# Attention of a transformer layer: all weighing of a step moved into the second round of its step

### What is the reference?

```python
qkv = jnp.einsum('bsd,dhf->bshf', x, w_qkv) + b_qkv
q, k, v = jnp.split(qkv, 3, axis=-1)          # q and k are then rotated (rope)
scores = jnp.einsum('bhqd,bhkd->bhqk', q, k) / jnp.sqrt(jnp.float32(f))
scores = scores + alibi[None]
scores = jnp.where(causal == 0, -1000000000.0, scores)
weights = jax.nn.softmax(scores, axis=-1)
attn = jnp.einsum('bhqk,bhkd->bhqd', weights, v).transpose(0, 2, 1, 3)
```

### What does the change do?

`weigh` loses its round argument. It is called once per step, in round 1, and goes over all key tiles of the long tile and then of the short tile. Round 0 on TensorE is left with scores and transposes. As the long tile's first 8 transposed blocks of a step are now read after those of the next step have been written, `pt` gets two places for them, by the parity of the step (`pt_place`). `row_min` is indexed by parity of the step and kind of tile in place of the tile. The orders of ScalarE and VectorE are not changed.

```diff
-        pt = [sb("long_pt", [P, 2, NT, P]), sb("short_pt", [P, 2, STEPS, P])]
+        pt = [sb("long_pt", [P, 2, NT + STEPS, P]), sb("short_pt", [P, 2, STEPS, P])]
...
-        row_min = sb("row_min", [P, NT, 2, NT // 4])
+        row_min = sb("row_min", [P, 2, 2, 2, NT // 4])
...
+        def pt_place(step, kind, k):
+
+            if kind:
+                return k
+            return k + STEPS if k >= STEPS else k + step % 2 * STEPS
...
-            def weigh(step, r):
+            def weigh(step):
                 n = of_pair(step)
                 done = set()
-                for e in reversed(round_groups(step, r)):
+                for e in reversed(round_groups(step, 0) + round_groups(step, 1)):
                     if by_act(e) not in done:
                         done.add(by_act(e))
                         wait_copied(pe, e)
-                if r == 0:
-                    if step % STEPS == 0:
-                        pe.wait_ge(v_loaded[n % 2], (n // 2 + 1) * 16)
-                    if steps(step - 1):
-
-                        pe.wait_ge(normed, step)
-                cut = 4 * CUT_GROUPS
-                long, short = (query_tile(step, kind) for kind in range(2))
-                for kind, t, tiles in ([(0, long, range(0, cut))], [(0, long, range(cut, long + 1)),
-                                                                    (1, short, range(0, short + 1))])[r]:
-                    for k in tiles:
+                if step % STEPS == 0:
+                    pe.wait_ge(v_loaded[n % 2], (n // 2 + 1) * 16)
+                if steps(step - 1):
+
+                    pe.wait_ge(normed, step)
+                for kind in range(2):
+                    t = query_tile(step, kind)
+                    for k in range(t + 1):
                         for head in range(2):
                             d = slice(head * DH, (head + 1) * DH)
-                            last = pe.matmul(ps_v[d, kind, :], v[:, n % 2, k, d], pt[kind][:, head, k, :],
+                            last = pe.matmul(ps_v[d, kind, :], v[:, n % 2, k, d], pt[kind][:, head, pt_place(step, kind, k), :],
                                              start=k == 0, stop=k == t)
-                if r:
-                    last.then_inc(pv_done, 1)
+                last.then_inc(pv_done, 1)
...
                 for r in range(ROUNDS):
                     if steps(step + 1):
                         score(step + 1, r)
-                    if steps(step - 1):
-                        weigh(step - 1, r)
+                    if r and steps(step - 1):
+                        weigh(step - 1)
                     if steps(step):
                         turn(step, r)
```

More of the change, by code:

```diff
@@ L689, in exp @@
                     r = rows_of(step, kind)[:, head, 0:width(t)]
-                    act.activation(r, r, ACT.Exp, bias=row_min[:, t, head, last:last + 1], scale=-1.0,
+                    act.activation(r, r, ACT.Exp, bias=row_min[:, step % 2, kind, head, last:last + 1], scale=-1.0,
                                    accum_out=row_sum[:, kind, head:head + 1]).then_inc(exped, 1)
@@ L698, in evacuate @@
                         act.wait_ge(turned, TURN_PLACE[e] + 1)
-                        act.activation(pt[kind][:, head, k0:k0 + k, :],
+                        at = pt_place(step, kind, k0)
+                        act.activation(pt[kind][:, head, at:at + k, :],
                                        ps[:, bank(e), 0:k * P].rearrange("p (k c) -> p k c", k=k),
@@ L754, in add_bias @@
                             bias[:, of_pair(step) % 2, head, off:off + w],
-                            1.0, row_min[:, t, head, c - 1:c] if c else 3.0e38, ALU.add, ALU.min,
-                            row_min[:, t, head, c:c + 1]).then_inc(biased, 1)
+                            1.0, row_min[:, step % 2, kind, head, c - 1:c] if c else 3.0e38, ALU.add, ALU.min,
+                            row_min[:, step % 2, kind, head, c:c + 1]).then_inc(biased, 1)
             def invert(step):
@@ L781, in evacuate @@
                 dve.wait_ge(turned, TURN_PLACE[e] + 1)
-                dve.tensor_copy(pt[kind][:, head, k0:k0 + k, :],
+                at = pt_place(step, kind, k0)
+                dve.tensor_copy(pt[kind][:, head, at:at + k, :],
                                 ps[:, bank(e), 0:k * P].rearrange("p (k c) -> p k c", k=k)).then_inc(out_by_dve, 1)
```

### What does the profiler show before the change?

One profiled execution on the slowest core, in us unless ns is written; L12 is line 12 of the kernel. 1 busy time (PEld: TensorE's weight loads), 2 busy tenths in 40 slices (PEclk: granted clock), 3 DMA queues, 4 the chain that ended last, 5 costly groups with the idle time before them and its releaser, 6 DMA issues. The chain is left out here.

```text
span 2656.1 us, 57146 instructions
## 1 busy us (share of the span) xinstructions
PE 2537.6 (96%) x22246; PEld 2154.2 (81%) x22246; DVE 1718.0 (65%) x4489; ACT 1372.3 (52%) x2447; POOL 695.5 (26%) x478
## 2 busy tenths in 40 slices
PE   5999599999999999999999999999599999999998
PEld 4888488888888888888888888888588988888887
DVE  6888577777777777777777777777341631722613
ACT  3000066666666676666667666666253443444432
POOL 3666554044134224314404413400000000000000
PEclk9999799999999999999999999999799999999999
DMA  4677712112212212212221221210543444545444
GB/s 140 201 207 216 238 33 85 67 61 75 80 48 89 84 32 89 83 42 78 85 67 61 75 86 43 88 38 31 184 159 143 175 176 147 200 159 189 145 148 153
DMA packets 143889, 298.73 MB, mean 112 GB/s; under 512 B 20100, under 2 KB 63108, under 8 KB 135688
## 3 DMA queue, kind: packets, MB, share of 16 engines
q1 hardware_dynamic: 129608, 274.42, 30.3%
q10 hardware_dynamic: 14016, 20.62, 2.8%
HBM read 198.50 MB, written 96.47 MB: 111 GB/s over the span
## 5 line engine op out<-in xcount | busy, mean ns | idle before, releaser
L699 ACT ACTIVATE long_pt<-ps_ring 128x512 f32<-128x512 f32 (+1 forms) x448 | 242.7, 573 | 464.3 <-PE ps_ring L840 463.4
L752 DVE CUSTOM_DVE_ANT_0 long_rows<-ps_ring,bias,row_min 128x512 f32<-128x512 f32 (+3 forms) x640 | 398.2, 667 | 83.1 <-PE ps_ring L829 83.1
L690 ACT ACTIVATE long_rows<-long_rows,row_min 128x1152 f32<-128x1152 f32 (+7 forms) x256 | 414.8, 1631 | 8.6 <-DVE row_min L752 8.6
L840 PE MATMUL ps_ring<-ident,long_rows 128*128 128x128 f32 x3200 | 413.0, 277 | 2.2 <-ACT long_rows L690 1.6
L873 PE MATMUL ps_v<-long_pt,v 128*64 128x128 f32 x6400 | 405.7, 277 | 0.0
L873 PEld LDWEIGHTS ps_v<-long_pt,v 128*64 128x64 f32 x6400 | 344.1, 137 | 73.5 <-issue 64.6
L840 PEld LDWEIGHTS ps_ring<-ident,long_rows 128*128 128x128 f32 x3200 | 344.1, 140 | 54.7 <-issue 52.5
L782 DVE COPY long_pt<-ps_ring 128x512 f32<-128x512 f32 (+1 forms) x448 | 258.8, 602 | 110.8 <-PE ps_ring L840 110.7
L829 PE MATMUL ps_ring<-k_hi,q_hi 64*128 64x512 f32 (+2 forms) x1280 | 262.4, 405 | 29.1 <-DVE k_lo L737 27.8
L660 POOL CAST piece_hi<-piece 128x512 fp32r<-128x512 f32 x48 | 29.5, 614 | 960.7 <-DVE lo_max L788 511.8
L752 DVE CUSTOM_DVE_ANT_0 long_rows<-ps_ring,bias 128x512 f32<-128x512 f32 x256 | 166.7, 689 | 148.9 <-PE ps_ring L829 148.9
(11 more groups left out here) (124 smaller groups left out, 4798.5 us busy)
## 6 DMA issues: line engine op xcount, KB each, us to landing
slab_hi<-slab_scratch SPq DMA_DIRECT2D x100, 512.0 KB, 3.7
slab_lo<-slab_scratch SPq DMA_DIRECT2D x100, 512.0 KB, 4.6
qk_scratch<-turned_qk SPq DMA_DIRECT2D x256, 64.0 KB, 2.2
qk_scratch<-turned_qk ACTq DMA_DIRECT2D x256, 64.0 KB, 2.4
v_scratch<-v_rows SPq DMA_DIRECT2D x16, 1024.0 KB, 4.6
v<-v_scratch SPq DMA_DIRECT2D x16, 1024.0 KB, 6.1
attn_scratch<-o_turned SPq DMA_DIRECT2D x256, 64.0 KB, 1.6
hb_lo<-attn_scratch SPq DMA_DIRECT2D x16, 1024.0 KB, 10.6
```

The source lines that it names most:

```text
L690: act.activation(r, r, ACT.Exp, bias=row_min[:, t, head, last:last + 1], scale=-1.0, accum_out=row_sum[:, kind, head:head + 1]).then_inc(e ...
L699: act.activation(pt[kind][:, head, k0:k0 + k, :], ps[:, bank(e), 0:k * P].rearrange("p (k c) -> p k c", k=k), ACT.Copy).then_inc(out_by_ac ...
L752: dve.tensor_tensor_reduce(rows_of(step, kind)[:, head, k0:k0 + w], ps[:, bank(("s", unit, head)), 0:w], bias[:, of_pair(step) % 2, head, ...
L840: last = pe.transpose(ps[:, bank(e), j * P:(j + 1) * P], rows_of(step, kind)[:, head, (k0 + j) * P:(k0 + j + 1) * P], ident[:])
```

### How fast was the old version?

| | |
|---|---|
| time, median of 3 runs (lowest, highest) | 2656.87 us (2656.25, 2660.46) |
| the profiled execution's own time | 2657.86 us |
| its span in the profile | 2656.1 us |
| PE busy (matmuls), share of the span | 2537.6 us (96%) |
| DVE (VectorE) busy | 1718.0 us (65%) |
| ACT (ScalarE) busy | 1372.3 us (52%) |
| PE busy in 1000 to 1100 us, inside attention | 99.07 us |
| ACT busy in the same stretch | 67.85 us |
| granted TensorE clock in the same stretch | 1.00 of full speed |

### What was expected?

The prediction took TensorE as the bound in attention. A wait of 1.2 us less 0.19 us saved, over 128 steps, made about 129 us of loss, and a few for restarts: 2788 us, range 2752 to 2825 us.

### Did it help?

Run time went up by 6.5%.

| | before | after |
|---|---|---|
| median time (lowest, highest; 4 runs each) | 2656.94 us (2656.25, 2660.46) | 2822.82 us (2821.09, 2853.05) |
| profiled execution's own time, span | 2657.86 us, 2656.1 us | 2821.09 us, 2819.3 us |
| PE busy, share of the span | 2537.6 us (96%) | 2541.1 us (90%) |
| granted TensorE clock, mean | 0.986 | 0.987 |

The change makes the kernel slower: ratio 1.0648, 95% interval 1.0576 to 1.072. One of the four executions after took 2853.05 us at a granted clock of 0.934, which widens the interval and lifts the ratio above that of the medians (2822.82 / 2656.94 = 1.0624).

What follows compares the result with a forecast made beforehand.

Steps and rivals of the forecast that it cites:

- The bound: In attention, TensorE was said to issue without a pause, with 11.89 us from one transposed inverse to the next.
- The chain: In each step, ScalarE's long exponentials follow its inverse copy, which follows TensorE's transposed inverse; second ready after 4.1 us.
- The wait: Before head 1's round-0 transposes, TensorE waits for ScalarE's second long exponential: 1.2 us per step in the mean.
- The saved visit: One visit to weighing fewer per step on TensorE returns 0.19 us, 24 us over 128 steps.
- The sum: Over the attention's steps, 128 x (1.2 - 0.19) = about 129 us lost, and a few for restarts.
- Other work that slips: ScalarE's later work gets more room from the longer round 1; TensorE hardly waits for it, so this returns nothing.

### Why the direction was right and the size too small

The main cause is the one forecast: with the weighing gone from between the scores and the transposes of round 0, TensorE waits for ScalarE's long exponentials, 164.4 us in all in the changed kernel against 1.6 us before, in a loss of 166 us (2656.94 to 2822.82). The forecast was 2788 us, 131 us of loss, with a range of 2752 to 2825; the median lies at the upper edge of that range, and the mean ratio of 1.0648 gives 2829 us, just above it. The step that failed is the size of the wait: forecast at 1.2 us per step, it took 1.51.

- *The bound*: that TensorE issues without a pause in attention held: PE was busy for 99.07 of the 100 us from 1000 to 1100 before, 89.90 after. It was not quite without a wait, though: with ScalarE's long exponentials cut to the last 512 columns of each row, and the others left as they are, the old order gains 9 us.
- *The chain*: in each step the long exponentials were to come behind ScalarE's copy of the inverse row sums, and that copy behind TensorE's transposes of them. This held: by tile width, the first exponential starts 0.72 to 1.00 us after these transposes start. The second exponential was forecast to hand over 4.1 us after that start. It ends at 4.11 us in the mean of 99 steps, and head 1's transposes start at 4.34 us.
- *The wait*, forecast at 1.2 us per step, is the term that was mis-sized. Round 0 ends at 5.34 us (0.33 for the inverse, 2.40 for the scores, 2.61 for the transposes) after the inverse's transposes start; with the exponentials cut short in the same order it ends at 3.83. That is 1.51 us of wait, its restarts included. Of the 0.3 us that lacked, about 0.14 is the handover: the forecast let TensorE start about when ScalarE's sum is read out, with 0.1 us for it, and from the end of the exponential to the transposes pass 0.23 us in the mean. Another 0.12 is the chain's start, taken as 0.73 us from one step where the mean is 0.85. Each restart costs some more: 0.99 us from head 1's transposes to the next scores, about 0.95 without a wait. The forecast's arithmetic was slightly off as well: the moment at which TensorE reaches head 1's transposes, 1.94 us plus half of 1.73, is 2.81 us and not 2.85, and 4.1 less 2.85 is 1.25 and not 1.2. Its spread over the tiles came out: 0.38 us of recorded wait a step at the narrowest and 1.88 at the widest, where 0.4 and 2 were forecast.
- *The saved visit* to weighing, forecast at 0.19 us per step, gives 0.16: weighing takes 3.86 us in one row and 1.90 + 2.12 in two. It is real, but small beside the wait.
- *The sum* then is 1.51 - 0.16 - 0.06 (the wait that was there before) - 0.02 (transposes of round 1) = about 1.27 us per step, 163 us. That the recorded waits of 164.4 us come so near to the loss is in part chance: by the starts the wait costs 128 x 1.51 = 193 us, and the other three terms take 30 us off.
- *Other work that slips*: nothing else was thought to bind. With the exponentials cut short in the changed order the kernel took 2676.96 us, not less than before, as the scores of round 1 then come 0.37 us a step later, about 0.2 of it for a PSUM bank that VectorE empties late. In the changed kernel the exponentials hide this.

That the order and no other part of the change is the cause is shown by three runs: with the new storage and the old order the kernel took 2656.54 us, with half of the moved weighing back in round 0 2719.11 us, and with the changed order and short exponentials 2676.96 us.

On the handover, the Trainium skill, Perfetto Trace Analysis, section "DVE / Act Engine Instruction (TENSOR_ADD, Activation, etc)", says that the profiled window of a ScalarE instruction ends when its writes are acknowledged, and that the semaphore's way to the other engines comes after it. The trace agrees: at the narrowest tile the row of ScalarE's sum read-out ends at 1076.70 us, and of TensorE the next weight load starts at 1076.81 and the transposes at 1076.84, 0.11 and 0.14 us later.

### What carries over to other kernels?

Work that stands between a producer's launch and its consumer on the bounding engine is a shield; before moving it, lay the producer's chain beside the work that would be left, for the widest tile too and with the handover. Merging two visits gave 0.16 us a step here, and taking away 1.9 us of cover cost 1.5. When a wait is taken off such a chain, look for the next one right behind it: with the exponentials cut short here, scores waited for a PSUM bank.

### What did the runs show that was not expected?

Reading out a row sum is a row of its own on ScalarE (0.19 us, 1076.51 to 1076.70). It overlaps the end of the exponential, and the consumer on TensorE starts 0.14 us after the read-out's end and 0.23 us after the exponential's, in the mean. VectorE's copy of the inverse, which has no such row behind it, ends at 1073.25 us, also 0.14 us ahead of its consumer on TensorE (1073.39). So the read-out seems to stand ahead of the handover; no run tests it alone. And a queue in which all pieces seemed to be ready had two engines close behind it: with no weighing ahead of the transposes, ScalarE cost 1.5 us a step, and with ScalarE's part cut, the next scores came 0.37 us late, about 0.2 of it behind VectorE.

The Trainium skill, Perfetto Trace Analysis, section "Optimization Strategy", says that the same gap repeated on the engine that should be saturated can mean too little room for the next tile. The trace agrees for the small gap alone: with the changed order and short exponentials, the second block of round-1 scores came about 0.2 us a step later, where it needs a PSUM bank that VectorE had yet to empty. The wait of 1.5 us a step in the changed kernel was for a chain of instructions on ScalarE.
